# Attention front of an eight-core encoder kernel: padded transposed context loaded first, dummies in TensorE's early waits, scores and products reordered

## The chip, the cores and the metric

The kernel runs on eight cores of one Trainium2 chip (two dies, cores 0 to 3 and 4 to 7). Each core takes one of the eight batch elements and runs the same program on its own data; the cores exchange nothing. The metric is the device time in microseconds of the slowest core.

## The reference

For each batch element x is 128 tokens by 128 features and the context 120 rows by 128. Four residual layers follow one another:

```
x += cross_attention(q = layernorm(x), k = v = ctx)     # 16 heads of 8; one 8x8 Wq, Wk, Wv for all heads; softmax; Wo
x += moe(layernorm(x))                                  # 2 shared + 16 routed GELU experts of width 64, top 4 by softmax
x += cross_attention(layernorm(x), ctx, key mask)       # one head of 128, with biases; masked keys get -1e9
x += fff_attention(layernorm(x))                        # q, k, v each: depth-4 binary tree picks 1 of 16 ReLU leaves of
                                                        # width 64, plus leaf bias; then softmax(q k^T / sqrt(128)) v
```

A float32 result is wanted.

## The kernel before, in words

Each engine has its own instruction list, written by hand in one block, and every dependence is a semaphore; so the order on each engine is the order of the text. All tokens of a core stand on the 128 partitions (or, transposed, on the 128 columns), and everything stays in SBUF and the eight PSUM banks.

**Loads.** SyncE issues, in this order, head weights (`headw`, 8 KB), transposed context (`ctxT`, 128 lines of 480 bytes), `packv` (value and output weights, context), `packc` (all second-attention weights and constants), the MoE weights, the mask (spread over 128 partitions), leaf biases, tree, and the two large leaf weights (L201 to L211). ScalarE's queue issues only x (L311).

**Front.** TensorE starts with six dummy matmuls of 512 columns on zeros (`warm`, L563), which compute nothing. Then comes the fold Wk by Wq (L570), which VectorE masks to the block form `wqk` (L421), and the keys raised by it (L574). Keys and normalized queries are split into a half-precision high part and remainder, laid out four wide per head (`ks4` as high, low, high, low; `xs4` as high, high, low, low), so that one half-precision matmul of 32 rows gives a head's whole score. ScalarE and VectorE make the four parts one by one (L313 to L317, L426 to L436). TensorE transposes both (L580, L585), makes the product of value and output weights (L590), and two engines copy the stacks out.

**First attention.** Per phase p (4 phases of 4 heads) there are scores with tokens on the rows (`scores`, L609, for the row maximum only), transposed scores (`scoresT`, L618), the subtraction of the maximum added into the same PSUM bank (`less_max`, L625), ScalarE's exponential (L329), and denominators and values (`values`, L632). VectorE takes the maxima (L404). Their order on TensorE is written out at L653 to L668. Then follow the context products of the second attention: keys and values (L604), products with its query and output weights (L673, L674, L678); between them stands the first attention's output product `Y0` (L677), which needs `onT` (L450). VectorE adds the stream (L454) and takes the mean square (L392), POOL raises it to rstd (L221), and TensorE transposes the new stream (L684) for the router's logits (L687), and spreads rstd (L699).

**POOL** works strictly in order. Ahead of the rstd of stream 1 it has the centring of a bias row (`center_row(1)`, L262 and L264, which waits for ScalarE's sum at L334) and two operations on the mask (L281, L282).

**Behind.** MoE up and down (L694, L716), second attention (L733 to L740), the trees and leaves (L751 to L790) and the self attention (L817 to L825), with dummies in many waits. VectorE splits the leaf biases into three half-precision parts; the last part (`lpart[2]`, L501) stands ahead of the second attention's masked scores (L507).

Of the kernel before, what the change touches and what calls it, by code (L numbers as in the profile page):

```python
# [23 lines left out]
S2 = 120  # L24
# [24 lines left out]
C_END = C_P1 + 1  # L49
# [3 lines left out]
def build(nc: bass.Bass, x, headw, ctxT, packv, packc, tree, mask, up0, down0, w1, w2, leafb, out):  # L53
    stack = ExitStack()
    with stack:
# [3 lines left out]
        def sem(name):  # L59
# [13 lines left out]
        ctx_sb = pv[0:S2, V_CTX:V_END].rearrange("s (j p e) -> s j p e", p=PER, e=HD)  # L73
        biases = pc[:, C_ROW:C_ROW + 2 * D].rearrange("p (a d) -> p a d", a=2)
# [11 lines left out]
        x0c = sb("x0c", [T, HEADS, HD])  # L86
# [51 lines left out]
        s_x, s_kw, s_ct, s_tree, s_pvl, s_pc, s_mask = (  # L138
            sem(n + "_loaded") for n in ("x", "headw", "ctxT", "tree", "packv", "packc", "mask"))
# [8 lines left out]
        s_ln0, s_r0, s_x0c, s_xh, s_xl, s_xs, s_xTp, s_xst = (  # L148
            sem("ln0_step"), sem("rstd0"), sem("x_centred"), sem("x_hi"), sem("x_lo"), sem("x_split"), sem("x_stack_psum"), sem("x_stack"))
# [50 lines left out]
        def _(sp):  # L200
            sp.dma_start(headw_sb[:, :], headw).then_inc(s_kw, 16)  # L201
            sp.dma_start(ctxT_sb[:, :], ctxT).then_inc(s_ct, 16)
# [4 lines left out]
            sp.dma_start(mask_sb[:, :], mask.broadcast_to([128, S2])).then_inc(s_mask, 16)  # L207
# [9 lines left out]
        def _(pool):  # L217
# [52 lines left out]
            pool.tensor_tensor(x0b[:, 0:D].rearrange("t (g e) -> t g e", e=HD), x0c[:, :, :],  # L270
# [9 lines left out]
            pool.wait_ge(s_mask, 16)  # L280
# [107 lines left out]
        def _(dve):  # L388
# [27 lines left out]
            def by_head(rows_):  # L416
                return rows_.rearrange("t (g e) -> t g e", e=HD)
# [141 lines left out]
        def _(pe):  # L559
# [350 lines left out]
```

## Time and profile before

| | us |
|---|---|
| median of 3 runs (49.14 to 49.54) | 49.43 |
| the profiled execution | 49.87 |
| span of its slowest core, core 7 | 48.1 |
| spans of cores 0 to 7 | 47.8, 47.8, 47.8, 43.6, 47.0, 47.1, 47.6, 48.1 |
| TensorE busy on core 7 | 41.1 (85%) |
| VectorE, ScalarE, POOL busy | 24.6, 18.2, 19.4 |
| chain that ended last | TensorE 68%, DMA 9%, ScalarE 5%, POOL 5%, VectorE 4% |
| HBM read | 5.34 MB |

The span goes from a core's first instruction to its last; the execution's own time has a little on either side of it. A busy TensorE is one that has a matmul in its pipeline, which says nothing of how fast that matmul runs.

### The profile page before, as it was taken

Reading aid. Unit: us, or ns where it says so; the run is one execution under the profiler, and the core shown is the slowest. Engines: PE = TensorE matmul, PEld = TensorE weight load, DVE = VectorE, ACT = ScalarE, POOL = GpSimd, SP = SyncE. Lnnn points to the kernel's source line nnn. Section 1 sums busy time; section 2 is a strip of 40 time slices with the busy share of each in tenths; the row PEclk is TensorE's granted clock in tenths of the full one; section 3 lists DMA queues with packets and bytes.
Section 4 is the critical chain, followed back from the end, with each engine's and each line's share of the span. In section 5 each row is a group of like instructions: output and inputs, shape, how many; then the busy total and the mean of one; then the engine's idle time right before and its main releaser. Section 6 shows DMA issues by size and latency. Waiting matters only on the chain.

```text
span 48.1 us, 901 instructions; the slowest of 8 cores (43.6 to 48.1 us)
## 1 busy us (share of the span) xinstructions
PE 41.1 (85%) x321; PEld 30.3 (63%) x321; DVE 24.6 (51%) x67; ACT 18.2 (38%) x54; POOL 19.4 (40%) x50
## 2 busy tenths in 40 slices
PE   1999569979999993959999996999999999999500
PEld 1315409757768953538989252467899999998200
DVE  0052844398900073529699854415699999023020
ACT  0900062504444007347999605020288442003400
POOL 4994040297089001899900240081019955000000
PEclk9999999999999999999999999999999999999999
DMA  0295999899899998820000000000000000000001
GB/s 0 70 104 102 252 302 337 242 294 278 329 378 358 378 331 286 286 112 20 0 0 0 0 0 7 0 14 0 0 0 7 0 0 0 0 0 0 0 0 55
DMA packets 1664, 5.46 MB, mean 114 GB/s; under 512 B 455, under 2 KB 1020, under 8 KB 1404
## 3 DMA queue, kind: packets, MB, share of 16 engines
q1 hardware_dynamic: 1516, 5.34, 37.4%
q10 hardware_dynamic: 144, 0.07, 0.5%
q8 instruction: 2, 0.03, 0.2%
q14 instruction: 2, 0.02, 0.1%
HBM read 5.34 MB, written 0.07 MB: 113 GB/s over the span
## 4 chain that ended last, share of the span: by engine, by line
PE 68%; DMA 9%; ACT 5%; POOL 5%; DVE 4%; issue 3%; SPq 1%; DVEq 0%
PE bank L790 11%; PE bank L775 10%; DMA ctxT_sb<-in_ctxT 9%; PE bank L632 8%; PE bank L625 5%; PE bank L716 5%; PE bank L694 4%; PE bank L563 4%; PE bank L751 2%; PE bank L618 2%; PE bank L574 2%; PE bank L609 2%; DVE negmax L404 1%; PE bank L604 1%; POOL rowsc L264 1%
## 5 line engine op out<-in xcount | busy, mean ns | idle before, releaser
L563 PE MATMUL bank<-zero 128*128 128x512 f16 x25 | 9.1, 459 | 1.0 <-DVE zero L408 1.0
L307 POOL TENSOR_TENSOR hid<-biased,taken 128x512 f32<-128x512 f32 x3 | 3.9, 1290 | 3.8 <-ACT biased L371 3.7
L775 PE MATMUL bank<-x3nT,w_sb 128*128 128x128 f32 x40 | 5.2, 281 | 0.0
L371 ACT ACTIVATE biased<-bank,pc 128x128 f32<-128x128 f32 x12 | 3.4, 368 | 3.9 <-PE bank L775 3.9
L775 PEld LDWEIGHTS bank<-x3nT,w_sb 128*128 128x128 f32 x40 | 4.7, 192 | 0.3 <-issue 0.2
L221 POOL TENSOR_TENSOR rstd<-ve,minushalf 128x1 f32<-128x1 f32 x3 | 2.0, 667 | 6.4 <-DVE ve L392 6.4
L563 PEld LDWEIGHTS bank<-zero 128*128 128x128 f16 x25 | 2.9, 120 | 2.6 <-issue 1.3
L329 ACT ACTIVATE probT<-bank 120x512 f32<-120x512 f32 x4 | 2.4, 597 | 3.6 <-PE bank L625 3.6
L790 PE MATMUL bank<-hid,w_sb 128*128 128x128 f32 x32 | 3.7, 275 | 0.0
L790 PEld LDWEIGHTS bank<-hid,w_sb 128*128 128x128 f32 x32 | 3.7, 192 | 0.0
L539 DVE SCALAR_TENSOR_TENSOR hid<-biased,taken 128x512 f32<-128x512 f32 x3 | 3.5, 1164 | 0.1
L447 DVE RECIPROCAL rden<-bank 128x128 f32<-128x128 f32 x1 | 1.0, 958 | 4.0 <-PE bank L632 4.0
L625 PE MATMUL bank<-identh,negmax 128*120 128x128 f16 x16 | 2.7, 326 | 0.3 <-DVE negmax L404 0.3
L404 DVE TENSOR_REDUCE negmax<-bank 128x4 bf16<-128x480 f32 x4 | 2.4, 653 | 0.9 <-PE bank L609 0.9
L625 PEld LDWEIGHTS bank<-identh,negmax 128*120 128x120 bf16 x16 | 2.0, 211 | 1.1 <-DVE negmax L404 0.5
L632 PE MATMUL bank<-probT,ones 120*32 120x128 f32 x32 | 2.6, 419 | 0.0
L632 PE MATMUL bank<-probT,vpad 120*32 120x128 f32 x32 | 2.5, 404 | 0.0
L790 PE MATMUL bank<-w_sb,hid 128*128 128x128 f32 x16 | 2.3, 276 | 0.0
L276 POOL TENSOR_TENSOR downc<-down_sb,downc 128x1152 f32<-128x1152 f32 x1 | 2.1, 2126 | 0.1
L618 PE MATMUL bank<-xst,kst 32*120 32x128 f16 x16 | 2.0, 318 | 0.0
L716 PE MATMUL bank<-downc,gated 128*128 128x129 f32 x16 | 2.0, 279 | 0.0
L790 PEld LDWEIGHTS bank<-w_sb,hid 128*128 128x128 f32 x16 | 2.0, 191 | 0.0
(191 smaller groups left out, 81.2 us busy)
## 6 DMA issues: line engine op xcount, KB each, us to landing
w_sb<-in_w SPq DMA_DIRECT2D x2, 1536.0 KB, 14.4
down_sb<-in_down SPq DMA_DIRECT2D x1, 576.0 KB, 7.0
up_sb<-in_up SPq DMA_DIRECT2D x1, 576.0 KB, 10.4
pc<-in_packc SPq DMA_DIRECT2D x1, 430.0 KB, 5.3
pv<-in_packv SPq DMA_DIRECT2D x1, 192.0 KB, 4.2
leafb_sb<-in_leafb SPq DMA_DIRECT2D x1, 192.0 KB, 9.7
x_sb<-in_x ACTq DMA_DIRECT2D x1, 64.0 KB, 1.9
out<-out_sb SPq DMA_DIRECT2D x1, 64.0 KB, 1.6
```

Of the source, the lines that this page charges most:

```text
L307: pool.tensor_tensor(hid[:, 4 * g:4 * g + 4, :], biased[:, 4 * g:4 * g + 4, :], taken_of(g), ALU.mult).then_inc(s_hp, 1)
L329: act.activation(probT[:, p, :], SCT[p][0:S2, :], ACT.Exp, scale=SCALE).then_inc(s_p, 1)
L371: last = act.activation(biased[:, k, :], FUP[g % 4][:, k % 4 * T:(k % 4 + 1) * T], ACT.Relu, bias=pc[:, C_B1 + k:C_B1 + k + 1])
L404: dve.tensor_reduce(negmax[:, p, :], SC[p][:, 0:GROUPS * S2].rearrange("t (j k) -> t j k", k=S2), AX.X, ALU.max, negate=True).then_inc(s_n ...
L539: dve.scalar_tensor_tensor(hid[:, 4 * g:4 * g + 4, :], biased[:, 4 * g:4 * g + 4, :], 0.0, taken_of(g), ALU.max, ALU.mult).then_inc(s_hv, 1)
L563: pe.matmul(where[:, :], zero[:, :].broadcast_to([128, 128]), zero[:, :].broadcast_to([128, 512]), start=True, stop=True)
L618: pe.matmul(SCT[p][0:S2, j * T:(j + 1) * T], keys(p, j), queries(p, j), start=(j == 0), stop=False, tile_position=(32 * p, 0), skip_group_ ...
L625: last = pe.matmul(SCT[p][0:S2, j * T:(j + 1) * T], negmax[:, p, j:j + 1].broadcast_to([T, S2]), identh[:, :], start=False, stop=True, ski ...
L632: last = pe.matmul(out[32 * j:32 * j + 32, 0:T], weights(j, p), probT[:, p, j * T:(j + 1) * T], start=p == 0, stop=p == PER - 1, tile_posi ...
L716: return pe.matmul(Y1[:, 0:DM], src[:, c, :], downc[:, c, :], start=first, stop=last)
L775: last = pe.matmul(FUP[g % 4][:, i * T:(i + 1) * T], w1_sb[:, c * 128:(c + 1) * 128], xnT[3][:, :], start=True, stop=True)
L790: return pe.matmul(FACC[net][:, 0:128], *((w, act) if net < 2 else (act, w)), start=start, stop=stop)
```

## The change

- The mask is no tensor of its own any more: its bytes stand in 30 more columns of `packc`, which each core now has in a version of its own, and POOL waits for `packc` instead.
- `ctxT` is padded to 128 columns (lines of 512 bytes) and is issued ahead of `headw`. The matmuls read its first 120 columns.
- Doubled parts: centred x, queries and keys are written in two copies by one instruction over a broadcast input, instead of by an instruction and a copy. The centring of x stands ahead of `wqk` on VectorE.
- TensorE's dummies: five instead of six at the start, one more behind the query transposes, one more behind the value-output product, two behind the first context products, and the two around the transposing of stream 1 are gone.
- All scores and transposed scores stand ahead of the first `less_max`.
- `Y0` stands ahead of the products with the query and output weights; the product with the output weights moves behind the logits. The wait for `packc` moves ahead of the last `values`.
- ScalarE copies the transposed stream 1 ahead of its copies of the context products.
- `lpart[2]` moves behind the reciprocal of the second attention's sums.

```diff
@@ -46,11 +46,12 @@
 C_BK, C_BV, C_BQ, C_NB, C_TH, C_B1 = range(C_ND + NETS * NODES, C_ND + NETS * NODES + 6)
 C_P0 = C_B1 + NETS * CH
 C_P1 = C_P0 + 1
-C_END = C_P1 + 1
+C_M = C_P1 + 1
+C_END = C_M + S2 // 4
...
@@ -63,14 +64,14 @@
...
-        headw_sb, ctxT_sb = sb("headw_sb", [HD, K_END]), sb("ctxT_sb", [D, S2])
+        headw_sb, ctxT_sb = sb("headw_sb", [HD, K_END]), sb("ctxT_sb", [D, 128])
...
         tree_sb = sb("tree_sb", [NETS * NODES, H_END], F16)
-        mask_sb = sb("mask_sb", [128, S2], U8)
...
         ctx_sb = pv[0:S2, V_CTX:V_END].rearrange("s (j p e) -> s j p e", p=PER, e=HD)
+        mask_sb = pc[:, C_M:C_END].bitcast(U8)
...
@@ -83,7 +84,7 @@
...
-        x0c = sb("x0c", [T, HEADS, HD])
+        x0c = sb("x0c", [T, HEADS, 2, HD])
...
@@ -198,13 +199,12 @@
...
         def _(sp):
+            sp.dma_start(ctxT_sb[:, :], ctxT).then_inc(s_ct, 16)
             sp.dma_start(headw_sb[:, :], headw).then_inc(s_kw, 16)
-            sp.dma_start(ctxT_sb[:, :], ctxT).then_inc(s_ct, 16)
             sp.dma_start(pv[:, :], packv).then_inc(s_pvl, 16)
             sp.dma_start(pc[:, :], packc).then_inc(s_pc, 16)
             sp.dma_start(down0_sb[:, :, :], down0).then_inc(s_down0, 16)
             sp.dma_start(up0_sb[:, :], up0).then_inc(s_up0, 16)
-            sp.dma_start(mask_sb[:, :], mask.broadcast_to([128, S2])).then_inc(s_mask, 16)
             sp.dma_start(leafb_sb[:, :, :], leafb).then_inc(s_leafb, 16)
             sp.dma_start(tree_sb[:, :], tree).then_inc(s_tree, 16)
             sp.dma_start(w1_sb[:, :], w1).then_inc(s_w1, 16)
...
             center_row(1)
-            pool.wait_ge(s_mask, 16)
+            pool.wait_ge(s_pc, 16)
             pool.tensor_scalar(mscale[:, :], mask_sb[:, :], SCALE, None, ALU.mult).then_inc(s_mk, 1)
             pool.tensor_scalar(mneg[:, :], mask_sb[:, :], -NEG, NEG, ALU.mult, ALU.add).then_inc(s_mk, 1)
...
@@ -310,11 +310,8 @@
...
             act.wait_ge(s_kk, 1)
-            act.activation(ks4[:, :, 0, :], FOLD[0:S2, D:2 * D].rearrange("k (g e) -> k g e", e=HD), ACT.Copy).then_inc(s_kh, 1)
-            act.wait_ge(s_kh, 1)
-            act.activation(ks4[:, :, 2, :], ks4[:, :, 0, :], ACT.Copy).then_inc(s_kh, 1)
-            act.wait_ge(s_xh, 1)
-            act.activation(xs4[:, :, 1, :], xs4[:, :, 0, :], ACT.Copy).then_inc(s_xs, 1)
+            act.activation(ks4[:, :, 0:3:2, :], FOLD[0:S2, D:2 * D].rearrange("k (g e) -> k g e", e=HD)[:, :, None, :].broadcast_to(
+                [S2, HEADS, 2, HD]), ACT.Copy).then_inc(s_kh, 1)
...
@@ -332,11 +329,11 @@
...
             act.activation(rowsc[:, 1, 0:D], biases[:, 1, :], ACT.Copy, accum_out=rsum[:, 1:2]).then_inc(s_rsum, 1)
+            act.wait_ge(s_xcTp, 1)
+            act.activation(xcT[1][:, :], XT1[:, 0:T], ACT.Copy).then_inc(s_xcT, 1)
             act.wait_ge(s_cp, 5)
             act.activation(aK[:, :], CTXP[:, 0:S2], ACT.Copy).then_inc(s_cpr, 1)
             act.activation(cB[:, :], CTXP[:, 128:128 + S2], ACT.Copy).then_inc(s_cpr, 1)
-            act.wait_ge(s_xcTp, 1)
-            act.activation(xcT[1][:, :], XT1[:, 0:T], ACT.Copy).then_inc(s_xcT, 1)
...
@@ -413,27 +410,23 @@
...
-            def by_head(rows_):
-                return rows_.rearrange("t (g e) -> t g e", e=HD)
-
+            def twice(rows_):
+                return rows_.rearrange("t (g e) -> t g e", e=HD)[:, :, None, :].broadcast_to([rows_.shape[0], HEADS, 2, HD])
+
+            dve.tensor_scalar(x0c[:, :, :, :], twice(x_sb[:, :]), mv[:, 0:1], None, ALU.subtract).then_inc(s_x0c, 1)
             dve.wait_ge(s_same, 3)
             dve.wait_ge(s_fold, 1)
             dve.tensor_tensor(wqk[:, :], FOLD[:, 0:D], same_head[:, :, :].rearrange("d h e -> d (h e)"), ALU.mult).then_inc(s_wqk, 1)
-            dve.tensor_scalar(x0c[:, :, :], by_head(x_sb[:, :]), mv[:, 0:1], None, ALU.subtract).then_inc(s_x0c, 1)
             dve.wait_ge(s_r0, 1)
             dve.wait_ge(s_x0c, 1)
-            dve.tensor_scalar(xs4[:, :, 0, :], x0c[:, :, :], rstd[:, 0:1], None, ALU.mult).then_inc(s_xh, 1)
+            dve.tensor_scalar(xs4[:, :, 0:2, :], x0c[:, :, :, :], rstd[:, 0:1], None, ALU.mult).then_inc(s_xh, 1)
             dve.wait_ge(s_xh, 1)
-            dve.scalar_tensor_tensor(xs4[:, :, 2, :], x0c[:, :, :], rstd[:, 0:1], xs4[:, :, 0, :], ALU.mult, ALU.subtract
-                                     ).then_inc(s_xl, 1)
-            dve.wait_ge(s_xl, 1)
-            dve.tensor_copy(xs4[:, :, 3, :], xs4[:, :, 2, :]).then_inc(s_xs, 1)
+            dve.scalar_tensor_tensor(xs4[:, :, 2:4, :], x0c[:, :, :, :], rstd[:, 0:1], xs4[:, :, 0:2, :], ALU.mult, ALU.subtract
+                                     ).then_inc(s_xs, 1)
             dve.wait_ge(s_kh, 1)
-            dve.tensor_tensor(ks4[:, :, 1, :], by_head(FOLD[0:S2, D:2 * D]), ks4[:, :, 0, :], ALU.subtract).then_inc(s_kl, 1)
-            dve.wait_ge(s_kl, 1)
-            dve.tensor_copy(ks4[:, :, 3, :], ks4[:, :, 1, :]).then_inc(s_kl, 1)
+            dve.tensor_tensor(ks4[:, :, 1:4:2, :], twice(FOLD[0:S2, D:2 * D]), ks4[:, :, 0:3:2, :], ALU.subtract).then_inc(s_kl, 1)
             dve.wait_ge(s_xTp, 1)
             dve.tensor_copy(xst[:, :, :].rearrange("p j t -> p (j t)"), XST_P[:, :].bitcast(F16)[:, 0:GROUPS * T]).then_inc(s_xst, 1)
             dve.wait_ge(s_kTp, 2)
@@ -497,10 +490,6 @@
...
-            dve.wait_ge(s_leaf, 3)
-            dve.scalar_tensor_tensor(lpart[2][:, :, :], lpart[1][:, :, :], pc[:, C_P1:C_P1 + 1], lres[:, :, :], ALU.mult, ALU.add
-                                     ).then_inc(s_leaf, 1)
...
             dve.wait_ge(s_as, 1)
             dve.wait_ge(s_r, 2)
...
             dve.reciprocal(p1rec[:, :], p1sum[:, :]).then_inc(s_ar, 1)
+            dve.wait_ge(s_leaf, 3)
+            dve.scalar_tensor_tensor(lpart[2][:, :, :], lpart[1][:, :, :], pc[:, C_P1:C_P1 + 1], lres[:, :, :], ALU.mult, ALU.add
+                                     ).then_inc(s_leaf, 1)
+
             dve.wait_ge(s_ar, 1)
             dve.wait_ge(s_av, 1)
...
@@ -564,23 +557,23 @@
                               stop=True)
             pe.wait_ge(s_zero, 1)
-            warm(6)
+            warm(5)
             pe.wait_ge(s_kw, 16)
             pe.matmul(FOLD[:, 0:D], headw_sb[:, K_WK:K_WK + D], headw_sb[:, K_WQ:K_WQ + D], start=True, stop=True).then_inc(s_fold, 1)
             warm(1)
             pe.wait_ge(s_ct, 16)
             pe.wait_ge(s_wqk, 1)
-            pe.matmul(FOLD[0:S2, D:2 * D], ctxT_sb[:, :], wqk[:, :], start=True, stop=True).then_inc(s_kk, 1)
+            pe.matmul(FOLD[0:S2, D:2 * D], ctxT_sb[:, 0:S2], wqk[:, :], start=True, stop=True).then_inc(s_kk, 1)
             warm(1)
-            pe.wait_ge(s_xs, 2)
+            pe.wait_ge(s_xs, 1)
             pe.wait_ge(s_idh, 2)
             for j in range(GROUPS):
                 last = pe.transpose(XST_P[:, :].bitcast(F16)[:, j * T:(j + 1) * T], xs4[:, PER * j:PER * j + PER, :, :].rearrange("t g c e -> t (g c e)"), identh[:, :])
             last.then_inc(s_xTp, 1)
-            pe.wait_ge(s_kl, 2)
-            pe.wait_ge(s_kh, 2)
+            warm(1)
+            pe.wait_ge(s_kl, 1)
             for j in range(GROUPS):
                 last = pe.transpose(KST_P[j // 2][:, :].bitcast(F16)[:, j % 2 * S2:(j % 2 + 1) * S2], ks4[:, PER * j:PER * j + PER, :, :].rearrange("k g c e -> k (g c e)"),
                                     identh[0:S2, 0:S2])
...
             pe.matmul(CVO_P[:, :], pv[:, V_WV:V_WV + 128], pv[:, V_WO:V_WO + 128], start=True, stop=True).then_inc(s_cvop, 1)
+            warm(1)
             pe.wait_ge(s_xst, 1)
             pe.wait_ge(s_kst, 2)
...
-
-            def context_products():
-
-                pe.wait_ge(s_pc, 16)
-                for i, w in ((0, C_AK), (1, C_AV)):
-                    pe.matmul(CTXW[:, i * 128:i * 128 + S2], pc[:, w:w + 128], ctxT_sb[:, :], start=True, stop=True
-                              ).then_inc(s_cp, 1)
...
                 pe.wait_ge(s_p, p + 1)
+                if p == PER - 1:
+                    pe.wait_ge(s_pc, 16)
                 den = attend(DEN, ones_of, p)
                 val = attend(OT, values_of, p)
                 if p == PER - 1:
@@ -653,38 +642,37 @@
             scores(0)
             scores(1)
             scoresT(0)
+            scores(2)
             scoresT(1)
-            scores(2)
-            less_max(0)
             scores(3)
             scoresT(2)
+            scoresT(3)
+            less_max(0)
             less_max(1)
-            scoresT(3)
             less_max(2)
             values(0)
             less_max(3)
             values(1)
             values(2)
             values(3)
-            context_products()
+            for i, w in ((0, C_AK), (1, C_AV)):
+                pe.matmul(CTXW[:, i * 128:i * 128 + S2], pc[:, w:w + 128], ctxT_sb[:, 0:S2], start=True, stop=True).then_inc(s_cp, 1)
+            warm(2, bank[0])
             pe.wait_ge(s_id, 2)
-
-            pe.wait_ge(s_cpr, 2)
-            pe.matmul(CTXP[:, 0:S2], pc[:, C_AQ:C_AQ + 128], kT1[:, :], start=True, stop=True).then_inc(s_cp, 1)
-            pe.matmul(CTXP[0:S2, 256:256 + D], vT1[:, :], pc[:, C_AO:C_AO + 128], start=True, stop=True).then_inc(s_cp, 1)
             pe.wait_ge(s_onT, 1)
             pe.wait_ge(s_cvoc, 2)
             pe.matmul(Y0[:, 0:DM], onT[:, :], cvoc[:, :], start=True, stop=True).then_inc(s_y0, 1)
+            pe.wait_ge(s_cpr, 2)
+            pe.matmul(CTXP[:, 0:S2], pc[:, C_AQ:C_AQ + 128], kT1[:, :], start=True, stop=True).then_inc(s_cp, 1)
+
+
+            pe.wait_ge(s_xc, 1)
+            pe.transpose(XT1[:, 0:T], xc[1][:, 0:D], ident[:, :]).then_inc(s_xcTp, 1)
             pe.matmul(CTXP[:, 128:128 + S2], pc[:, C_BQ:C_BQ + 1].broadcast_to([128, 128]), kT1[:, :], start=True, stop=True
                       ).then_inc(s_cp, 1)
-            warm(1, bank[0])
-
-
-            pe.wait_ge(s_xc, 1)
-            pe.transpose(XT1[:, 0:T], xc[1][:, 0:D], ident[:, :]).then_inc(s_xcTp, 1)
-            warm(1, bank[0])
             pe.wait_ge(s_xcT, 1)
             pe.matmul(LOG[:, 0:EXPERTS], xcT[1][:, :], pc[:, C_RT:C_RT + EXPERTS], start=True, stop=True).then_inc(s_lg, 1)
...
-        own = {"x": np.ascontiguousarray(f["x"][b]), "ctxT": np.ascontiguousarray(f["ctx_1024"][b].T), "packv": packv,
-               "mask": np.ascontiguousarray(f["mask_BxS2_bk0"][b][None])}
+        ctxT = np.zeros((D, 128), np.float32)
+        ctxT[:, 0:S2] = f["ctx_1024"][b].T
+        packcb = packc.copy()
+        packcb.view(np.uint8)[:, 4 * C_M:4 * C_END] = f["mask_BxS2_bk0"][b]
+        own = {"x": np.ascontiguousarray(f["x"][b]), "ctxT": ctxT, "packv": packv, "packc": packcb,
+               }
```

## Rows read from the trace of the kernel before

**Rows 1.** The page's head line, all cores.

```profile
span 48.1 us, 901 instructions; the slowest of 8 cores (43.6 to 48.1 us)
```

**Rows 2.** Chains of waits (start us, us, what) of cores 3, 4, 0 and 7.

```profile
11.50 1.45 PE bank L632 x48
...
14.22 2.12 PE bank L632 x48
...
7.27 0.40 PE bank L585 x4
7.67 0.54 PE bank L590 x2
...
11.38 0.61 PE bank L618 x4
...
14.23 2.72 PE bank L632 x48
...
14.78 2.60 PE bank L632 x48
```

**Rows 3.** Stretches of core 0 (two) and core 3: length, busy us (instructions), PEclk, DMA.

```profile
8.14:9.20 1.06, 1.06 (x21) 0.86 (x20) 0.44 (x1) 0.66 (x4) 0.40 (x2) 1.00 0.94 270
...
9.47:16.95 7.48, 7.48 (x93) 5.73 (x93) 3.36 (x5) 2.39 (x4) 3.99 (x7) 1.00 1.01 351
...
8.67:12.94 4.27, 4.27 (x93) 3.46 (x93) 3.13 (x5) 2.39 (x4) 2.52 (x7) 1.00 0.55 166
12.94:17.12 4.18, 2.87 (x18) 1.89 (x18) 2.00 (x6) 1.87 (x9) 3.55 (x7) 1.00 0.95 285
```

**Rows 4.** Groups of instructions of core 3, TensorE, from 4.37 to 6 us.

```profile
L563 PE MATMUL bank<-zero 128*128 128x512 f16 x2 | 0.9, 428 | 0.0
```

**Rows 5.** Timeline of core 0, front (start us, us, engine, line, operation).

```profile
0.98 2.74 PE L563 MATMUL bank<-zero 128*128 128x512 f16 x6 [0.98 <-DVE zero L408]
...
3.66 0.79 PE L570 MATMUL bank<-headw_sb 8*128 8x128 f32 x2
...
4.56 0.29 DVE L421 TENSOR_TENSOR wqk<-bank,same_head 128x128 f32<-128x128 f32 x1 [1.18 <-PE bank L570]
...
5.00 0.75 PE L574 MATMUL bank<-wqk,ctxT_sb 128*120 128x128 f32 x2
...
5.79 0.28 ACT L313 ACTIVATE ks<-bank 120x128 f16<-120x128 f32 x1 [3.31 <-PE bank L574]
...
7.06 0.61 PE L585 MATMUL bank<-identh,ks 120*128 120x120 f16 x4
...
7.71 0.28 DVE L440 COPY kst<-bank 128x240 f16<-128x240 f16 x1
```

**Rows 6.** DMA issues of cores 0 and 7: KB, us from issue to landing.

```profile
ctxT_sb<-in_ctxT SPq DMA_DIRECT2D x1, 60.0 KB, 1.8
...
ctxT_sb<-in_ctxT SPq DMA_DIRECT2D x1, 60.0 KB, 4.2
```

**Rows 7.** Timeline of core 7: a VectorE operation 256 wide.

```profile
23.24 0.41 DVE L481 TENSOR_TENSOR mscaled<-bank,rb 128x256 f32<-128x256 f32 x1
```

**Rows 8.** Timeline of core 7: output product, mean square, rstd of stream 1.

```profile
18.13 0.29 DVE L450 TENSOR_TENSOR onT<-bank,rden 128x128 f32<-128x128 f32 x1
...
19.32 0.39 PE L677 MATMUL bank<-cvoc,onT 128*128 128x129 f32 x2
...
20.42 0.08 DVE L392 DVE_READ_ACCUMULATOR2_ANT ve<- 128x1 f32 x1
...
20.93 0.57 POOL L221 TENSOR_TENSOR rstd<-ve,minushalf 128x1 f32<-128x1 f32 x1
```

**Rows 9.** Timeline of core 7: rstd of stream 2 and the masked scores.

```profile
27.31 0.88 POOL L221 TENSOR_TENSOR rstd<-ve,minushalf 128x1 f32<-128x1 f32 x1 [3.16 <-DVE ve L392]
...
27.64 0.48 PE L733 MATMUL bank<-aKm,x2cT 128*128 128x120 f32 x2
...
28.28 0.34 DVE L507 SCALAR_TENSOR_TENSOR s<-bank,rstd,cmask 128x120 f32<-128x120 f32 x1 [0.52 <-PE bank L733]
```

More of the change, by code:

```diff
@@ L48, with build @@
 C_P1 = C_P0 + 1
-C_END = C_P1 + 1
+C_M = C_P1 + 1
+C_END = C_M + S2 // 4
 H_END = NETS * 128
-def build(nc: bass.Bass, x, headw, ctxT, packv, packc, tree, mask, up0, down0, w1, w2, leafb, out):
+def build(nc: bass.Bass, x, headw, ctxT, packv, packc, tree, up0, down0, w1, w2, leafb, out):
     stack = ExitStack()
@@ L135, in build @@
         x3full, out_sb = sb("x3full", [T, D]), sb("out_sb", [T, D])
-        s_x, s_kw, s_ct, s_tree, s_pvl, s_pc, s_mask = (
-            sem(n + "_loaded") for n in ("x", "headw", "ctxT", "tree", "packv", "packc", "mask"))
+        s_x, s_kw, s_ct, s_tree, s_pvl, s_pc = (
+            sem(n + "_loaded") for n in ("x", "headw", "ctxT", "tree", "packv", "packc"))
         s_up0, s_down0, s_w1, s_w2, s_leafb = (sem(n + "_loaded") for n in ("up0", "down0", "w1", "w2", "leafb"))
@@ L677, in _ @@
             pe.matmul(Y0[:, 0:DM], onT[:, :], cvoc[:, :], start=True, stop=True).then_inc(s_y0, 1)
+            pe.wait_ge(s_cpr, 2)
+            pe.matmul(CTXP[:, 0:S2], pc[:, C_AQ:C_AQ + 128], kT1[:, :], start=True, stop=True).then_inc(s_cp, 1)
+            pe.wait_ge(s_xc, 1)
+            pe.transpose(XT1[:, 0:T], xc[1][:, 0:D], ident[:, :]).then_inc(s_xcTp, 1)
             pe.matmul(CTXP[:, 128:128 + S2], pc[:, C_BQ:C_BQ + 1].broadcast_to([128, 128]), kT1[:, :], start=True, stop=True
                       ).then_inc(s_cp, 1)
-            warm(1, bank[0])
-            pe.wait_ge(s_xc, 1)
-            pe.transpose(XT1[:, 0:T], xc[1][:, 0:D], ident[:, :]).then_inc(s_xcTp, 1)
-            warm(1, bank[0])
             pe.wait_ge(s_xcT, 1)
             pe.matmul(LOG[:, 0:EXPERTS], xcT[1][:, :], pc[:, C_RT:C_RT + EXPERTS], start=True, stop=True).then_inc(s_lg, 1)
+            pe.matmul(CTXP[0:S2, 256:256 + D], vT1[:, :], pc[:, C_AO:C_AO + 128], start=True, stop=True).then_inc(s_cp, 1)
             def moe_up(i, src):
@@ L875, in _layout @@
     shared = {
-        "headw": np.concatenate([np.tile(f["L0_xattn_Wk"], (1, HEADS)), np.tile(f["L0_xattn_Wq"], (1, HEADS))], axis=1), "tree": tree, "packc": packc,
+        "headw": np.concatenate([np.tile(f["L0_xattn_Wk"], (1, HEADS)), np.tile(f["L0_xattn_Wq"], (1, HEADS))], axis=1), "tree": tree,
         "up0": np.concatenate([up, up_shared], axis=1), "down0": np.concatenate([down, down_shared], axis=1),
@@ L886, in _layout @@
         packv[0:S2, V_CTX:V_END] = f["ctx_1024"][b]
-        own = {"x": np.ascontiguousarray(f["x"][b]), "ctxT": np.ascontiguousarray(f["ctx_1024"][b].T), "packv": packv,
-               "mask": np.ascontiguousarray(f["mask_BxS2_bk0"][b][None])}
+        ctxT = np.zeros((D, 128), np.float32)
[4 more added lines that the diff above has]
+               }
         cores.append({**own, **shared})
     return cores
-ORDER = ("x", "headw", "ctxT", "packv", "packc", "tree", "mask", "up0", "down0", "w1", "w2", "leafb")
+ORDER = ("x", "headw", "ctxT", "packv", "packc", "tree", "up0", "down0", "w1", "w2", "leafb")
 def kernel(**inputs):
```

6 lines of the change are left out of this document (3 added, 3 removed).

## The prediction

> **What bounds the kernel now.** I read the spans first: the slowest core takes 48.1 us, one core only 43.6 [rows 1]. The profiled execution took 49.87 us, so 1.77 us lie outside its slowest span, and it stands 0.44 above the median of 49.43. The chain of waits is 68% TensorE, so next I compared the chain of fast core 3 with others. The same 48 value products take 1.45 us on core 3, 2.12 on core 4 and 2.72 on core 0 [rows 2]. The table of stretches shows it whole: from the first max subtraction to the end of the values, 93 matmuls take 7.48 us on core 0 and 4.27 on core 3 [rows 3]. That is TensorE's clock at 1.2 against 2.4 GHz: six dummies of 512 columns need 2.74 us at the start, which is 1.2 GHz [rows 5]. The column PEclk shows 1.00 for both levels here; the durations must be read. On core 3 the clock rose early: its two dummies after 4.37 last 428 ns on average [rows 4], against some 0.6 us for each of the first six. On cores 4 and 0 it rose within the 48 products: with 2.9 us (twice 1.45) for all of them at the low level, 54% and 12% of them ran at the high one, which puts the rises at 15.5 and 16.8. Core 0's last pause was 9.20 to 9.47, between two stretches [rows 3], so 6 to 7.6 gapless us lie ahead of a rise, on core 3 3.4 (0.98 to 4.37). Behind the values all cores are alike: 4.18 us to the spread of rstd on core 3 [rows 3], and as long from 17.38 on core 7 [rows 2, 8].
>
> Core 7 is behind core 0 in front because its transposed context landed 4.2 us after issue, against 1.8 [rows 6].
>
> **The front, step by step**, on core 0's times [rows 5]. (a) One dummy less ahead of the fold, 0.43 us. The fold starts at 3.66 right behind the dummies; so at 3.23, if its weights are there. (b) wqk starts 0.90 behind it: 4.13. The centred x, now 256 wide and ahead of wqk on VectorE, takes about 0.41 (a 256-wide row is 0.41 [rows 7]) from 3.4 and is done by 3.8: hidden, with 0.3 to spare. The raised keys start 0.44 behind wqk: 4.57. (c) ScalarE's key copy starts 0.79 later, at 5.36. One 256-wide copy at about 0.4 replaces a first of 0.28, a second as long, and a query copy. VectorE's key remainder, 0.42, is then ready at 6.25; the queries, two operations of 0.4 and 0.5 behind wqk instead of three and a copy, at 5.4. (d) TensorE: the dummy behind the keys lasts to 5.54; query transposes 0.40, added dummy 0.43, key transposes at 6.37 (keys there by 0.12), 0.40, the value-output product 0.54 [rows 2], second added dummy 0.43: first scores at 7.75. The key stacks are ready 0.93 behind the key transposes (7.06 to 7.71, plus 0.28), at 7.3. Core 0 had 8.14. Next late is TensorE's own queue; each added dummy costs its 0.43 at the low clock, which is in the sum.
>
> (e) All 32 scores come first. The first 20 took 1.06 us (8.14 to 9.20 [rows 3]), so 1.70: until 9.45. The first maximum released its subtraction 1.33 behind the first score (8.14 to 9.47), so at 9.08 now, and the pause of 0.27 goes. Twelve scores leave the stretch of 7.48, where four in a row took 0.61 [rows 2] and the eight interleaved ones as long; 6.26 remain and the values end at 15.7 with the clock low throughout, against 16.95 on core 0 and 17.38 on core 7 [rows 2]. That is 1.7 us on core 7.
>
> (f) **The clock.** From 0.98 to the end of the values TensorE has no pause above 0.1 us. The latest rise seen lies 7.6 us behind the start of a gapless run; counted from 3.2, cautiously, that is 10.8. The 4.9 us from there to 15.7 shrink by 1 - 4.27/7.48 = 0.43, or 2.1. The values end at 13.6 against 17.38: 3.8 us in all. The bounds are 0 (rise as late as now) and 3.3 (rise at 8). I take 2.1: core 3 shows that early work can bring the rise, but core 0's own first 5 gapless us did not. VectorE and ScalarE don't take over, as core 3 ran the stretch in 4.27 with the same maxima and exponentials.
>
> (g) **The output product ahead of the context products, two dummies, the new order on ScalarE.** Old: onT is there at 18.42, the product starts only at 19.32, the mean square ends at 20.50. New: all 0.85 earlier. But POOL's rstd starts at 20.93 [rows 8], 0.43 behind its input, because the row sum, the centring and the two mask operations stand ahead of it on POOL. Their path begins with the first context products, which keep their place, and none of its steps changes. So I take 0, with bounds 0 and 0.43. Were this cover gone, the old order would cost its 0.85. The two dummies end before 18.46 at full clock; at the low one they delay the product by 0.4, inside the cover. The value-output context product moves behind the logits; its readers end in vom, wanted seven us later.
>
> (h) lpart's last step moves behind the reciprocal. Its old place was beside rstd 2, which took 0.88 on POOL against 0.57 for the first; S1 was done at 28.12, its reader began at 28.28 [rows 9]. I take 0.1, between 0 and 0.16. In the new place it stands in VectorE's wait for the second attention's output product, behind the reciprocal, and is to end within it; were it longer, the third update would start that much later.
>
> (i) Loads. The mask's transfer goes, so later loads are issued sooner on SyncE's queue; packc's lines grow by 120 bytes. Both are hidden: packc's first reader on ScalarE and TensorE's new wait for it, ahead of the last values, come long after it landed, as does POOL's. The context goes first and the head weights second, issued at 1.24. The second transfer landed 1.8 to 4.2 us after issue [rows 6], so at 3.0 to 5.4. I take 1.8, as 8 KB stand nearer to core 0's undisturbed 60 KB than to core 7's; the far end is rival 2.
> As to the padding itself: core 0's lines of 480 bytes landed in 1.8 us, so size is not what made core 7's late. The Trainium skill (DMA: Bandwidth & Descriptors, Specifications) has transfers under 512 bytes go by read-modify-write; by that rule the padding would free core 7 of its lateness, and the trace does not bear it out. The sum is the same by either.
>
> **Sum:** 49.87 - 3.8 - 0.1 = 46.0 us. The schedule is counted from a core's start, not from core 7's lateness, so I leave 46.0 for the median too.
>
> **The rivals.**
> 1. The clock rises as late as now. For it: core 0's 5 gapless us in front brought nothing, and its 93 matmuls needed seven more. Against it: core 3, and the closed pauses. Time: 49.87 - 1.7 - 0.1 = 48.1 us. Cores that rise near 13 lie between this and the forecast.
> 2. The head weights come late on some core, being second now. The slowest of eight decides. For it: core 7's context in that place. Against it: they are 8 KB at the head of that place. Landing after 3.5 us the fold starts 1.55 late, after 4.2 it starts 2.25 late. With the clock rising as much later as well, that is 47.6 to 48.3 us; with a late clock the values end at 17.3 to 18.0, so 49.7 to 50.4. This is the case on the other side: it needs over 3.3 us for the weights and a clock that stays low too.
> 3. The clock falls back where all cores are busy at full rate, or in the pause ahead of 21.56. Against it: core 3, at the high level early, with TensorE busy only 2.87 of the 4.18 us behind its values [rows 3], still ended at 43.6 us [rows 1], so its clock held. At the low level the next 6.6 busy us of TensorE would grow by up to 0.75, 5 us: 51 us.
> The Trainium skill (TensorE: Matmul & The Clock Gate, Part 1) states a limit of 13/16 of the clock when three cores of a die run dense matmuls. By that rule some 20 us behind the spread of rstd would gain 4.6, and the sum would be 50.6; this trace, with four such cores, shows no such level.
>
> **Chances.** Forecast 0.46; late clock 0.20; late weights with an early clock 0.16, with a late one 0.14, half at each end; rival 3 0.04. About 1% is what a measurement here can tell from no change. Faster by over 1%, below 48.94: 0.46 + 0.20 + 0.16 = 0.82. Within 1%: 0.07 and a little, 0.08. Slower: 0.10. The forecast's own range is 44.9 (rise near 8) to 46.8 (rise at 12.5). The range over the cases, 45.0 to 48.5, leaves out 0.18.
>
> **What would show it.** First scores at 7.75 on every core, no pause ahead of the first subtraction, the 48 value products near 1.45 us on the slowest core, and rstd still waiting for the mask steps, the spread 4.2 us behind the values. Wrong if there is a pause ahead of the fold (weights late); if the 48 products take 2.1 us or more (clock late); if rstd starts sooner behind the values; or if dummies behind the values last 0.6 us again.

## The result and the profile after

The changed kernel takes 47.33 us (median of four runs, 46.93 to 48.03) against 49.48 for the kernel before on the same chip (49.14 to 49.57). The ratio is 0.953, with an interval of 0.943 to 0.964; it leaves disturbed runs out, so it isn't quite the quotient of the medians. The sign held, and so did the range over the cases (45.0 to 48.5). The forecast's own range (44.9 to 46.8) did not: of the 3.4 us forecast against the 49.43 shown, 2.15 came.

The page of the profile after: its head line, the chain that ended last, and a group of its section 5 (busy us, mean ns, idle before).

```profile
span 45.4 us, 897 instructions; the slowest of 8 cores (43.9 to 45.4 us)
...
PE 74%; DMA 5%; POOL 5%; ACT 4%; DVE 3%; issue 2%; SPq 1%; DVEq 0%
...
L221 POOL TENSOR_TENSOR rstd<-ve,minushalf 128x1 f32<-128x1 f32 x3 | 1.7, 563 | 6.4 <-DVE ve L389 6.4
```

The slowest core needs 45.4 us instead of 48.1 [rows 1], and the execution took 47.11. The chain is still TensorE's. Where the 2.7 us of span went shows in the stretches of core 1, the slowest (length; busy us of PE, PEld, DVE, ACT and POOL with instructions; PEclk, DMA share, GB/s): the last 48 products with what stands before them, from there to the spread of rstd, and the rest.

```profile
12.51:14.78 2.27, 2.27 (x53) 1.92 (x53) 0.21 (x2) 0.60 (x1) 2.02 (x2) 1.00 1.00 321
14.78:18.96 4.18, 3.00 (x19) 1.97 (x18) 2.02 (x6) 1.83 (x9) 2.58 (x6) 1.00 1.02 327
18.96:45.40 26.44, 23.11 (x170) 18.70 (x170) 15.45 (x43) 10.91 (x33) 8.20 (x13) 0.98 0.08 30
```

The values end at 14.79 instead of 17.38 [rows 2]; the way to the spread of rstd is the same 4.18 us to the hundredth [rows 3, 8]; the rest takes 26.44 against 26.54. So everything but 0.1 was won ahead of the end of the values. The chain of core 7, whose loads came in time, shows this front undisturbed (start us, us, what):

```profile
0.98 2.31 PE bank L556 x5
3.30 0.72 PE bank L563 x2
...
4.57 0.75 PE bank L567 x2
5.32 0.43 PE bank L556
5.75 0.43 PE bank L573 x4
...
7.97 0.52 PE bank L596 x8
...
8.88 0.45 PE bank L605 x10
9.34 1.70 PE bank L612 x12
11.04 1.01 PE bank L619 x16
12.05 0.61 PE bank L612 x4
12.66 1.83 PE bank L619 x48
```

The stretch has no gap; the subtractions follow the scores at once. Read the level from equal groups: 16 products take 1.01 us here and 0.57 on core 4 below, so this core is at 1.2 GHz until 12.05 at least. Of the last 48 products the slowest ever seen took 2.72 us, on four cores before (core 0 in [rows 2]) and on six cores of the experiments, and the fastest 1.45; I take these for all at the low and all at the high level. Then (2.72 - 1.83)/1.27 = 70% ran at 2.4 GHz, and the clock rose 0.30 x 2.72 = 0.8 us behind 12.66, at 13.5. On core 1 (13.12, 1.67 us) it comes out at 13.6. Core 4 had the same front to within 0.02 us and rose early:

```profile
8.52 1.80 DVE negmax L401 x3
...
10.36 0.43 PE bank L612 x4
10.79 0.57 PE bank L619 x16
...
11.73 1.45 PE bank L619 x48
```

At the high level TensorE is through its scores early, and VectorE's three maxima (1.80 us) become the wait. Core 4's values end at 13.18, core 7's at 14.49: the clock makes 1.3 us between them, where it made 3.2 between cores before [rows 3].

The loads: the chains' first waits on cores 1 and 5, then core 6's.

```profile
1.22 2.43 DMA headw_sb<-in_headw
```
```profile
1.21 2.92 DMA headw_sb<-in_headw
```
```profile
0.79 2.70 DMA x_sb<-in_x
...
4.13 0.34 DVE x0c L416
4.47 0.21 DVE wqk L419
```

On cores 1, 3 (2.73) and 5 the 8 KB of head weights landed 2.4 to 2.9 us after issue and delayed the fold from 3.30 to between 3.69 and 4.18. On core 6, x came late, and wqk waited for the centring that the change had put ahead of it: raised keys at 4.82 instead of 4.57.

### The profile page after: what moved, and what is told of

Same layout as the page of the kernel before. It is cut to its first block, busy times and chain, and to the rows that moved or that the text cites. A ratio compares the mean times of both kernels' runs of the same rounds, so it can differ in the third digit from the quotient of the medians.

```text
span 45.4 us, 897 instructions; the slowest of 8 cores (43.9 to 45.4 us)
## 1 busy us (share of the span) xinstructions
PE 39.5 (87%) x322; PEld 29.2 (64%) x322; DVE 24.4 (54%) x65; ACT 17.7 (39%) x52; POOL 19.4 (43%) x50
## 4 chain that ended last, share of the span: by engine, by line
PE 74%; DMA 5%; POOL 5%; ACT 4%; DVE 3%; issue 2%; SPq 1%; DVEq 0%
PE bank L778 12%; PE bank L763 11%; PE bank L556 8%; PE bank L619 6%; DMA headw_sb<-in_headw 5%; PE bank L612 5%; PE bank L704 5%; PE bank L682 5%; PE bank L739 2%; PE bank L563 2%; PE bank L567 2%; PE bank L596 2%; PE bank L605 1%; PE bank L659 1%; POOL rowsc L264 1%
## 5 line engine op out<-in xcount | busy, mean ns | idle before, releaser
L556 PE MATMUL bank<-zero 128*128 128x512 f16 x26 | 9.8, 466 | 1.0 <-DVE zero L405 1.0
L619 PE MATMUL bank<-probT,ones 120*32 120x128 f32 x32 | 2.1, 346 | 0.0
L682 PE MATMUL bank<-x1nT,up_sb 128*128 128x128 f32 x14 | 1.9, 279 | 0.0
L619 PE MATMUL bank<-probT,vpad 120*32 120x128 f32 x32 | 1.9, 314 | 0.0
```

The costliest lines, as they stand in the source:

```text
L556: pe.matmul(where[:, :], zero[:, :].broadcast_to([128, 128]), zero[:, :].broadcast_to([128, 512]), start=True, stop=True)
L619: last = pe.matmul(out[32 * j:32 * j + 32, 0:T], weights(j, p), probT[:, p, j * T:(j + 1) * T], start=p == 0, stop=p == PER - 1, tile_posi ...
L682: last = pe.matmul(UP[i][:, (c - c0) * T:(c - c0 + 1) * T], up0_sb[:, c * 128:(c + 1) * 128], src[:, :], start=True, stop=True)
```

## The experiments

Every time is a median with lowest and highest, every ratio is to the kernel before on the same chip (49.5 to 49.6 us), with its interval. The theory after the result: the new block of scores shortens the front and makes TensorE's stretch dense, so the latest rise of the clock comes earlier; the other parts are worth tenths. The rival: the gain is the front's work (fused copies, dummies), and the order of the scores adds nothing of its own. The fused copies, the mask's new place and the later `lpart[2]` were not undone one by one, so what each is worth is not shown.

**The order of scores, undone and alone.** First the changed kernel with the old order.

```diff
-            scores(2)
             scoresT(1)
+            scores(2)
+            less_max(0)
             scores(3)
             scoresT(2)
-            scoresT(3)
-            less_max(0)
             less_max(1)
+            scoresT(3)
```

> The changed kernel with the old order of scores and subtractions on TensorE. Theory (all scores first saves TensorE's time at the low clock): 32 scores in 1.37 us become 2.3 and a pause of 0.27 for the first maximum returns, so 1.0 to 1.2 us later ends of the values on cores with a low clock, less on cores whose clock is up by then, as these wait for the maxima either way: 47.8 to 48.5 us. Rival (32-row scores in one block hold the clock's rise back, mixed with subtractions it comes earlier): the latest rise moves ahead of 13.4 and the time is 47.0 to 47.4 in spite of the longer program.

49.76 us (49.33 to 50.53), ratio 1.004 (0.999 to 1.009). The whole gain is gone, more than expected. The chain of core 3, the slowest at 47.6 us:

```profile
7.97 0.52 PE bank L596 x8
...
11.14 0.61 PE bank L605 x4
11.75 0.61 PE bank L612 x4
...
13.99 2.72 PE bank L619 x48
```

With the same first score the last 48 products start at 13.99, not 12.66: 1.33 us of mere length at the low level. Of these 0.27 are the old pause before the first subtraction, back at 8.96; the rest is slower scores. The four transposed scores between two subtractions take 0.61, while ten in a row take 0.45 in the block. And with 2.72 us none of the 48 is at the high level, so the clock rises at 16.7 or later: another 0.9. Core 4's 48 take 2.54, a rise near 16.3. Together 2.2 us of values. Six cores had risen by their first subtractions (core 0's take 0.43) and ended at 44.2 to 45.4; two hadn't, and these set the time.

Then the kernel before with the new order alone.

> The kernel before with the new order of scores alone (all scores and transposed scores ahead of the subtractions); front, loads and dummies as before. Theory: the dense block is what brings the rise forward, and is worth most of the gain: 49.6 minus 0.27 for the pause, 0.3 for the denser scores and about 1.0 for an earlier rise gives 47.8 to 48.3. Rival: the block is needed but not enough, since in front of it the kernel before starts its scores 0.2 us later and has fewer dummies; then some core rises as late as before and the time is 48.8 to 49.4.

48.18 us (47.27 to 48.38 in seven runs, two at 47.3 and five from 48.0 on; before 49.20 to 52.54, median 49.58). No interval is given for it, but all its runs lie below the lowest of before. The median is the theory's figure; the two fastest are as fast as the changed kernel. In these two the slowest core takes 45.5 us, in the other five 46.2 to 46.6. In the profiled execution (48.18) the slowest, core 7, shows:

```profile
5.79 0.28 ACT ks L313
6.10 0.31 ACT ks L315
6.41 0.21 ACT xs L317
...
9.58 1.70 PE bank L625 x12
...
12.90 2.72 PE bank L632 x48
```

The values end at 15.62 instead of 17.38 (16.95 on core 0, whose context was not late). But with the old front, in which TensorE waits for the single copies, the rise still comes late, at 15.6 or behind (2.72 us for the 48). So the front without the block brings nothing (the run above), the block alone 1.4 us by the median and 2.3 in its two fastest runs (49.58 - 47.27), both together 2.15. That the front adds something behind the block shows where the loads are in time on both sides: the slowest core takes 45.5 to 46.6 us in the seven runs with the block alone, and 44.8 to 45.3 in the four of the changed kernel with the head weights first (below). How much of this is the rise and how much the shorter front is open.

**The front's two added dummies.**

```diff
             last.then_inc(s_xTp, 1)
-            warm(1)
...
             pe.matmul(CVO_P[:, :], ...).then_inc(s_cvop, 1)
-            warm(1)
```

> The changed kernel without the two added dummies ahead of the scores (five remain at the start, and two old ones). Theory (work on the full array without pause ahead of the scores is what raised the clock at 8.3 to 9.2 us on half of the cores): the first scores come up to 0.5 us sooner, but pauses stand ahead of the key transposes and the scores, no core rises before 12 us or so, the slowest at 15 or later: 47.6 to 48.4 us. Rival (the dummies only take time, the clock would rise anyway): 46.6 to 47.0 us.

47.71 us (47.37 to 48.13), ratio 0.959 (0.951 to 0.968). This is 0.4 above the changed kernel, and the intervals overlap. The 48 products of its slowest core, core 3:

```profile
12.87 2.52 PE bank L617 x48
```

16% at the high level: a rise near 15.2. On the four cores whose 48 products start at 12.07, they take 1.91 to 2.35 us, so these rose at 13.1 to 14.0. The other three had their 48 products, from 11.7 to 12.3 on, wholly at the high level, against the expectation that none would rise before 12. With nearly the same fold (4.03, against 4.00 in the changed kernel) core 3 had its first scores at 8.18 instead of 8.73. So the dummies delay the scores by 0.55, and the latest rise was 1.6 later without them. That is one core in one execution, whose twin in the changed kernel rose early; on the late-rising cores with their loads in time the difference is small (13.1 to 14.0, against 12.8 to 13.7 in the changed kernel and with the head weights first). What the two are worth in time is not shown.

More of them: three instead of one behind the value-output product.

> The changed kernel with three dummies instead of one between the value-output product and the scores. Theory (full-array work ahead of the scores brings the rise, the block of 32-row scores does not): no core rises later than about 11 us, the cores that rose at 13.0 to 13.7 rise at 9.5 to 10.9; that wins 0.43 of some 3 us, 1.3, and costs 0.86 at the low clock on cores not yet up, so 46.6 to 47.1 us, and the cores come closer together. Rival (dummies only take time): the latest rise stays near 13 and the time is 47.8 to 48.2 us.

47.44 us (47.26 to 48.03), ratio 0.959 (0.954 to 0.964): no gain, though every core now has all its 48 products at the high level. The rise came as the theory said, the time did not. Core 7, the slowest:

```profile
1.22 3.16 DMA headw_sb<-in_headw
4.43 0.79 PE bank L563 x2
...
8.74 1.28 PE bank L556 x3
...
13.72 1.45 PE bank L619 x48
```

The dummies cost what the rise gives, and a late head weight (landed 3.16 after issue, fold at 4.43) now goes into the time in full, since no later clock hides it.

**The loads.** Head weights first, context second.

```diff
+            sp.dma_start(headw_sb[:, :], headw).then_inc(s_kw, 16)
             sp.dma_start(ctxT_sb[:, :], ctxT).then_inc(s_ct, 16)
-            sp.dma_start(headw_sb[:, :], headw).then_inc(s_kw, 16)
```

> The changed kernel with the head weights issued first again and the padded context second. Theory (the second place in the queue is what is late): the fold starts near 3.2 us on all eight cores instead of up to 4.2, and now the context is what lands late on some, at 3.0 to 5.4 us; it is wanted at 4.57, so the slowest core loses at most as much as before: 46.8 to 47.8 us, no clear difference to the changed kernel's 47.3. Rival (putting the context first is worth something by itself, 0.4 us or more): 47.8 us or slower, with raised keys after 5.0 on most cores. Rival (the late head weights cost a plain 0.5 us): 46.8 or less.

46.91 us (46.47 to 47.01), ratio 0.944 (0.936 to 0.951): 0.4 below, at the edge of what can be told. All four slow cores start their 48 products at 12.65 to 12.67; none was behind by its loads. The context, now second, landed 1.7 to 3.1 us after issue, and on all eight cores in time for its use at 4.57: the second place still brings late landings, but now to a tensor that can wait.

**The output product's place.** The old order of products, dummies and ScalarE's copies put back.

> The changed kernel with the old order behind the values: context products with query and output weights ahead of the output product, the two dummies around the transposing of stream 1 back, the two behind the first context products gone, ScalarE's copies in the old order. Theory (the early output product is hidden, since rstd waits on POOL for row sum, centring and mask steps): 47.3 us within 0.2, and the spread of rstd still 4.2 us behind the values. Rival (the early product is worth its 0.85 us, wholly or in part): 47.7 to 48.1 us.

47.23 us (46.98 to 47.83), ratio 0.950 (0.943 to 0.958): the same, with the spread of rstd 4.17 behind the values (14.88 to 19.05 on core 2, the slowest). What hides the product is POOL, on core 7 of the changed kernel:

```profile
16.92 0.07 DVE L389 DVE_READ_ACCUMULATOR2_ANT ve<- 128x1 f32 x1
...
17.78 0.29 POOL L282 TENSOR_SCALAR mneg<-pc 128x120 f32<-128x120 uint8 x1
18.04 0.57 POOL L221 TENSOR_TENSOR rstd<-ve,minushalf 128x1 f32<-128x1 f32 x1
```

rstd's input is there at 16.99 and POOL takes it at 18.04, behind the mask steps: 1.05 us, where it was 0.43 [rows 8]. The new place made the product earlier and the wait longer. So next this cover was taken away: rstd ahead of the centring and the mask steps.

```diff
+            rstd_of(1)
             center_row(1)
             pool.wait_ge(s_pc, 16)
             pool.tensor_scalar(mscale ...); pool.tensor_scalar(mneg ...)
-            rstd_of(1)
```

> The changed kernel with the rstd of stream 1 moved on POOL ahead of the row sum, the centring and the two mask operations, which then follow it. Theory (these stand between the early output product and its gain): the rstd starts when its input is there, 1.05 us sooner on the slowest core of the changed kernel (17.28 against 18.33), and the spread comes 3.1 us behind the values instead of 4.2: 46.1 to 46.6 us. Rival (the next wait, for the logits or the expert products, takes over, or the mask steps come late for the second attention): 47.0 us or more.

47.06 us (46.67 to 47.18), ratio 0.951 (0.944 to 0.959): short of what was expected, and by the intervals not to be told from the changed kernel. Behind the values core 7 gained 0.5 us (45.3 - 15.18 = 30.1, against 45.1 - 14.49 = 30.6). From the end of the values (15.18) on core 7 the chain reads:

```profile
18.70 0.27 ACT aK L335
18.97 0.16 ACT cB L336
19.14 0.25 ACT vo L337 x2
19.39 0.10 ACT lexp L339
19.51 1.28 ACT L342
...
21.01 0.43 ACT gelu L348 x2
```

ScalarE became the bound: three copies, the exponential, then 1.28 us of table load ahead of GELU. The same move in the kernel before:

> The kernel before with the same move on POOL alone: rstd of stream 1 ahead of row sum, centring and mask operations. Theory: the late output product is now the bound, so only the 0.43 us between the rstd's input (20.50) and its start (20.93) are won: 49.0 to 49.3 us. The difference to the run that does this in the changed kernel, 1.05 against 0.43, is then what the early output product is worth once its cover is gone, 0.6 to 0.85 us. Rival (POOL's queue was not what held rstd): 49.5 us as before.

49.43 us (49.28 to 50.10), ratio 0.997 (0.993 to 1.001), not to be told from no change. There the product still stood behind the context products. The 0.6 to 0.85 us expected between the two runs did not show: 0.27 were gained in the one (47.33 to 47.06) and 0.18 in the other (49.61 to 49.43), both within the noise. So the worth of the early product stays open.

**The moves together.** Head weights first, rstd ahead on POOL, without and with the two further dummies:

> The changed kernel with the head weights issued first and rstd ahead of the mask steps on POOL, but with one dummy ahead of the scores, not three. If the moves only add up: 47.33 minus 0.42 minus 0.27 gives 46.6. If the three dummies are needed because they bring all cores to an early rise and so let the other two count (the three together gave 1.3, apart 0.4, 0.3 and nothing), this is 46.6 or more, and 46.05 needed them. If the dummies are useless, this is as good as or better than the three: 46.0 or below.

> The changed kernel with head weights first, three dummies ahead of the scores and POOL's rstd ahead of the mask steps. Theory: the gains are in different stages and add up, 0.4 for the head weights, 1.0 for the rstd, 0.3 for the dummies: 45.4 to 46.0 us. Rival (each only moves the bound to another core or wait): 46.3 us or more, no better than the best of the three alone.

46.42 us (46.14 to 46.77), ratio 0.940 (0.934 to 0.946), and 46.05 (45.86 to 46.16), ratio 0.931 (0.927 to 0.935). The first two moves add up (46.6 was expected of that). The dummies that gave nothing alone give some 0.4 here: all eight cores have their 48 products at the high level, the loads delay no first score by more than 0.3 us, and in the repeated run below all cores end within 44.1 us. Last, aK and cB go out of ScalarE's queue behind the last product. For that the product `vo` gets another bank, as ScalarE would otherwise read aK and cB out of the bank that TensorE is writing `vo` into. A form that left `vo` where it was has no time. The expert products that follow in that bank wait for the copy:

```diff
-            act.wait_ge(s_cp, 5)
+            act.wait_ge(s_cp, 4)
             act.activation(aK ...); act.activation(cB ...)
-            act.activation(vo[:, :], CTXP[0:S2, 256:256 + D], ...)
+            act.wait_ge(s_cp, 5)
+            act.activation(vo[:, :], CTXW[0:S2, 256:256 + D], ...)
...
-            pe.matmul(CTXP[0:S2, 256:256 + D], vT1[:, :], ...)
+            pe.matmul(CTXW[0:S2, 256:256 + D], vT1[:, :], ...)
...
-                if UP[i] is CTXP:
+                if UP[i] is CTXP or UP[i] is CTXW:
```

> The three moves together, and ScalarE takes its copies aK and cB behind the fourth context product instead of the fifth; the fifth writes to the bank of the first context products. Theory: behind rstd 1 the three moves are bound by ScalarE: three copies in a row behind the fifth product, the exponential at 18.42, the table load for GELU of 1.28 us, the first GELU. With two copies out of that row the exponential starts when its input is there, some 0.3 us earlier, the table load and GELU follow: 0.2 to 0.3 below the three moves, 45.8. Rival: TensorE's ten expert matmuls and the gate are as late as the table load; then the down products do not start earlier and the time stays at 46.0 to 46.1.

> The three moves together once more, beside the kernel with the split copies, so that 0.2 us can be told on the same chip: 46.05 as measured.

45.58 us (45.57 to 45.74), ratio 0.921 (0.918 to 0.923), beside 45.90 (45.88 to 46.00), ratio 0.926 (0.924 to 0.929), for the three moves on the same chip. ScalarE's queue on core 7, first with the three moves, then with the split:

```profile
18.11 0.23 ACT L339 ACTIVATE lexp<-lshift 128x16 f32<-128x16 f32 x1
18.36 1.28 ACT L342 ACT_TABLE_LOAD   x1
19.65 0.20 ACT L342 ACTIVATE tiny<-tiny 1x1 f32<-1x1 f32 x1
```
```profile
17.85 0.21 ACT L340 ACTIVATE lexp<-lshift 128x16 f32<-128x16 f32 x1
18.07 1.28 ACT L343 ACT_TABLE_LOAD   x1
```

With rstd at the same time (16.47 and 16.51) the table load comes 0.29 sooner, and the time falls by 0.32. This is the fastest version found, 4.0 us below before and 1.75 below the changed kernel, which did not run beside it.

## Why the prediction was right, and where it was not

The forecast's values end at 13.6 on the slowest core, core 1's end at 14.79. The 1.19 between them fall to four steps:

| step | forecast | measured | difference |
|---|---|---|---|
| (d) first scores | 7.75 | 7.97 | +0.22 |
| (i) head weights on core 1, first scores | with the rest | 8.43 | +0.46 |
| (e) first score to end of values, low clock throughout | 15.7 - 7.75 = 7.95 | 12.66 + 2.72 - 7.97 = 7.41 | -0.54 |
| (f) gain by the clock | 2.1 | 13.12 + 2.72 - 14.79 = 1.05 | +1.05 |

**(a) to (c)** held to 0.1: fold 3.30, raised keys 4.57. The centring on VectorE was hidden except where x came late. **(d)** lost 0.2: the dummy behind the keys ends at 5.75; the forecast's 5.54 left part of the key product out (4.57 + 0.75 + 0.43 is 5.75).

**(e)** was right in its mechanism and 0.5 too small: no pause, and the denser block. The 32 scores took 1.37 us instead of 1.70 (7.97 to 9.34), and what stands behind them 6.04 instead of 6.26, as scores between other matmuls cost more than in a row, which the forecast took as equal.

**(f) is the step that failed, by its size.** The forecast put the latest rise at 10.8, from the rule that 7.6 gapless us bring it. That rule had two faults. It took twice 1.45 for 48 products at the low level and so read a rise at 16.8 out of core 0's 2.72; that is the low level throughout, and core 0 had not risen by 16.95. And core 7 now had 12.5 gapless us (0.98 to 13.5) ahead of its rise, so 7.6 of them do not bring it. What the runs show in its place is where the rise came latest, in one profiled execution each: at 16.7 or later with the interleaved order, 15.6 or later with the block alone, 15.2 without the two dummies, 13.6 with the change, and before the last 48 products everywhere with two dummies more. For the last step there are more cores: in the four executions profiled with three dummies ahead of the scores, all 32 cores had these products wholly at the high level; in the five of this front with one (the change, and the four edits of it that keep the one dummy and the block) 23 of 40, and in the one with none 3 of 8. So the dummies move the rise. Which property of the work counts was not measured by itself. The bound given, 0 to 3.3, held the 1.05. Rise times also differ by over three us between cores with the same front (cores 4 and 7), which a median of few runs can't average out, because the slowest core sets the time; that 47.33 lies where it does is in part the luck of these rises. In the slowest of the four runs (48.03) core 1 took 46.3 us.

"VectorE and ScalarE don't take over" was wrong for cores at the high level: there the maxima are the wait (1.80). On the slowest cores it held.

**(g)** held at 0, by the cover that was named. With the cover gone, 0.5 us came behind the values, and then ScalarE's table load took over, which the forecast had not named; what the early product had in that is open. **(h)** fits: the three rstd of core 1 take 563 ns on average where rstd 2 alone took 0.88 us [rows 9], and the part behind the spread shrank by 0.1. **(i)** missed: not every core had its head weights by 3.0. They landed at 3.65 to 4.13 on three of eight. The forecast had taken core 0's 1.8 us for the second transfer as the usual case, but before the change core 0 was one of two exceptions: the transfer landed 3.3 us after issue or later on six of the eight cores, as on core 4:

```profile
ctxT_sb<-in_ctxT SPq DMA_DIRECT2D x1, 60.0 KB, 3.7
```

In second place the padded context landed 1.7 to 3.1 us after issue (head weights first; 3.6 on one core with the three moves), the unpadded one 1.8 to 4.2. Whether the padding has a part in that was not tested by itself.

**The signs.** Of the forecast's own signs of being wrong one came, the pause ahead of the fold, on three cores. The first scores missed 7.75 on every core, and the 48 products of the slowest took 1.67 us, between the 1.45 of the forecast and the 2.1 of the late clock. The spread stayed 4.2 us behind the values.

**The rivals.** The late clock (48.1) was half true: the slowest cores rose late, but some three us sooner than in that case. Late head weights came on cores 1, 3 and 5, landing 2.4 to 2.9 us after issue instead of the 3.5 to 4.2 that the rival took. Cores 3 and 5 rose early and ended at 44.6, so its assumption that the clock rises later with them was wrong; core 1 had both, and set the time. The case on the other side needed more of each. The fall of the clock is real, and by the pause ahead of the spread of rstd, as rival 3 had it: with head weights first, core 1 (stretches as above), which was ahead, went through 17 to 21 at a mean granted clock of 0.57 and then on at 1.00.

```profile
10.00:17.00 7.00, 5.67 (x90) 4.10 (x89) 3.60 (x9) 3.32 (x12) 5.17 (x9) 1.00 1.05 324
17.00:21.00 4.00, 4.00 (x21) 3.85 (x22) 2.24 (x12) 3.05 (x7) 2.49 (x7) 0.57 0.82 283
21.00:25.00 4.00, 4.00 (x30) 2.96 (x29) 2.76 (x10) 2.61 (x5) 0.57 (x1) 1.00 0.01 3
```

It fell behind the thin stretch from the values to rstd, which the cores that kept the high level have too. It cost a core that had time to lose, so the slowest did not change. Elsewhere it did: in the profiled execution of the kernel before with rstd ahead (50.10 us), cores 1 and 6 were the slowest at 48.3 and 48.2 us; their clock had risen by 4.3, fell back by 7.6 and stayed low, on core 1 as follows:

```profile
7.60:21.00 13.40, 12.34 (x127) 9.38 (x123) 5.55 (x10) 4.12 (x13) 5.16 (x9) 0.50 0.84 279
```

As for a limit with all cores busy, the part behind the spread took 26.44 us against 26.54 before. The Trainium skill (TensorE: Matmul & The Clock Gate, Part 1) expects 13/16 of the clock from three dense cores of a die on; by that rule this part would be some 4.6 us longer (the prediction's estimate), and the trace shows none of it.

## What to carry to other kernels

While TensorE is at its low level, put like matmuls in a row: alternating narrow ones with full ones cost 1.1 us here even without the clock, and the pause for the first maximum 0.27 more. Where several cores run and the slowest counts, compare fast and slow cores of one run: the worth of an edit is what it does to the core whose clock rises last, and dummies pay only as far as nothing else delays that core. Before moving work ahead of a covered wait, take the cover away first, and look who is next: here POOL, then ScalarE's table load.

## What the runs showed of the hardware

- The clock's rise with the same instructions at the same times came before 10.4 on one core and at 13.5 on another. The column PEclk says 1.00 for both. With three dummies of 512 columns ahead of the scores all 32 profiled cores had risen before their last 48 products, with one 23 of 40.
- The 8 KB in second place on a queue landed 2.4 to 3.2 us after issue on several cores, where the 64 KB ahead of them took 2.2 on core 1. With the order turned round they were there by 3.3 on all cores, and the 64 KB, now second, took up to 3.6.
- ScalarE's switch from exponential to GELU costs 1.28 us for the load, and the next operation starts 0.01 behind it (18.36 + 1.28 = 19.64, then 19.65). The Trainium skill (ScalarE: Activation LUTs, What ACT_TABLE_LOAD costs) adds a drain of 1.38 us, 2.66 in all; in this queue no such drain shows.
